# A graph network with routed experts on one core: the first group's layers, the last third layer and the last two expert blocks in another order

## The chip, the cores and the metric

The kernel runs on one core of a Trainium2 chip. The metric is the time of one execution on the device, in microseconds; smaller is better.

## What is computed

64 graphs of 128 nodes with 128 features share one adjacency matrix. A normalised copy of the input passes three graph layers, whose weighting is the adjacency squared entry by entry, and is added to the input. Of that sum a normalised copy passes a layer of eight experts, of which each node takes the one with the highest gate value, and is added again. Cut to what matters:

```python
def gnn(x, adj, W1, W2, W3):
    conv = lambda x, W: einsum('nm,bmh->bnh', adj * adj, einsum('bnf,fh->bnh', x, W))
    return conv(relu(conv(relu(conv(x, W1)), W2)), W3)        # 128 -> 256 -> 512 -> 128

def ffn(h, gate_w, gate_b, w1, b1, w2, b2):                   # E = 8 experts, F = 512
    x = h.reshape(T, D)                                       # T = 8192, D = 128
    probs = softmax(x @ gate_w + gate_b); idx = argmax(probs); prb = probs[idx]
    pos = (cumsum(one_hot(idx)) * one_hot(idx)).sum(-1) - 1   # place in its expert's queue
    kept = pos < C                                            # C = 1280
    buf[idx, pos] = x                                         # dropped where not kept
    y = relu(buf @ w1 + b1) @ w2 + b2
    return nan_to_num(y[idx, min(pos, C - 1)] * prb * kept, nan=0, posinf=1e4, neginf=-1e4)

x = x + gnn(layernorm(x), adj, W1, W2, W3)
x = x + ffn(layernorm(x), gate_w, gate_b, w1, b1, w2, b2)
```

## The kernel before

The kernel is five programs written out by hand, one for each engine (SyncE L267, GpSimd L371, ScalarE L469, VectorE L659, TensorE L1133). Each engine runs its instructions in the order of the code, and semaphores are the only thing that ties them together. What stands late in one engine's program therefore waits for all that stands ahead of it there.

**Groups.** The 64 graphs are 16 groups of four. A group passes the layers a (normalised rows times the adjacency, L1167), b (first weights and ReLU, L1178), c (adjacency again, L1192), d (second weights, four chunks, L1139 to L1143), e (third weights), a turning of e's result by transposes (L1228) and f (adjacency and residual). Layers b, d, e, f and the experts' first layer multiply float32 numbers as three products of two rounded parts each: ScalarE makes the high part (L472), VectorE the low part, which is the number less its high part (L665), and `split` runs high by high, low by high, and, behind a wait for the moving operand's low part, high by low. The function `step(i)` of every engine holds d and e of group i, a to c of group i + 1, and the gate of group i - 1. Ahead of step 0 stands the first group's beginning: a, b and c of group 0, a of group 1, and the weights' splitting. Filler products of the identity (`keep_clock`, L1145) stand between them on TensorE: 8, 4, 4 and 3 calls of two instructions each.

**Gate.** `gate_t` transposes the normalised rows, `gate_logits` multiplies them with the gate's weights, `route` on VectorE picks the expert, `gate_counts` counts places, and GpSimd scatters each row with its index and probability into the table `slots` by four indirect transfers a group. For some groups the gate's weights stand in three bfloat16 parts, `gate_3`, which VectorE makes by six small operations in `rest_of_start` (L940 to L949).

**Experts.** 80 tiles of 128 slots form 21 blocks: 0 to 3 are the first slots of two experts each, 4 to 18 have four tiles of one expert, 19 and 20 two. A block is loaded from `slots` to `taken`, normalised to `xe` (`norm`, L958), transposed on TensorE (`transposes`, L1303), split to `xe_h` and `xe_l`, multiplied (`hidden`, `experts_out`), and finished by VectorE in pairs of tiles: six operations (`finish`, L995 to L1008) that cut infinities, clear NaN, cast the row numbers and add the residual. GpSimd then stores each tile by an indirect transfer to the output (`results`, L456). It drains behind blocks 7 and 14 (L464), and every engine drains at the program's end (L85). The first block is started in the last step (i = 15), between the products of the last e.

Of the kernel before, what the change touches and what calls it, by code (L numbers as in the profile page):

```python
# [25 lines left out]
P = 128  # L26
# [20 lines left out]
def adj_gnn_moe_kernel(nc, x, adj, gnn_w1, gnn_w2, gnn_w3, gate_w, gate_b, w1, b1, w2, b2, out):  # L47
# [37 lines left out]
    with ctx:  # L85
# [121 lines left out]
        a_done, ax_h_set, ax_l_set = sem("a_done"), sem("ax_h_set"), sem("ax_l_set")  # L207
        b_done, h1_set = sem("b_done"), sem("h1_set")
# [19 lines left out]
        y_cut_set, y_inf_set, y_fixed = sem("y_cut_set"), sem("y_inf_set"), sem("y_fixed")  # L228

# [22 lines left out]
        def y_place(n, h):  # L252

            at = halves_before(n) + h
            if n < 2:
                return ps_y[n], 2 * h * P
            return (ps_s, *ps_y)[(at - halves_before(2)) % 3], 0

# [113 lines left out]
        def _(pool):  # L372
# [75 lines left out]
            def results(n):  # L448
# [4 lines left out]
                for h in halves(n):  # L453
                    pool.wait_ge(res_set, halves_before(n) + h + 1)
                    for t in range(2 * h, 2 * h + 2):
# [14 lines left out]
        def _(act):  # L470
# [9 lines left out]
            act.wait_ge(gw1_in, 16)  # L480
            high(gw1_h[:, :], gw1[:, :], w_high)
            act.wait_ge(at_done, 1)
            high(at_f[:, :], ps_f[:, 0:P], at_split)
            high(at_h[:, :], ps_f[:, 0:P], at_split)

# [61 lines left out]
            act.wait_ge(gw3_in, 16)  # L547
            high(gw3_h[:, :, :], gw3[:, :, :], w_high)

# [19 lines left out]
            def times_prob(n, t):  # L569
# [6 lines left out]
                if t % 2:  # L576
                    op.then_inc(y_set, 1)
# [12 lines left out]
            def step(i):  # L590
# [5 lines left out]
                if not first and not last:  # L596
                    layer_a(i + 1)
                layer_d(i, 2)
# [7 lines left out]
                if last:  # L606
                    xe_high(0)
# [4 lines left out]
                if i - 1 >= THIRDS:  # L612
# [47 lines left out]
        def _(dve):  # L660
# [58 lines left out]
            v.tensor_tensor(adj_sq[:, :], adj_sb[:, :], adj_sb[:, :], ALU.mult).then_inc(sq_done, 1)  # L719
            dve.wait_ge(gw1_in, 16)  # L720
            dve.wait_ge(w_high, 1)
            low(gw1_l[:, :], gw1[:, :], gw1_h[:, :], w_low)
            ln1_apply(0)
            dve.wait_ge(at_split, 2)
            low(at_l[:, :], at_f[:, :], at_h[:, :], at_split)
            ln1_sums(1)
# [72 lines left out]
            def route(g):  # L799
                first_back = g == NG - BACK  # L800
# [4 lines left out]
                if first_back:  # L805
# [5 lines left out]
                                ).then_inc(below_set, 1)  # L811
                dve.wait_ge(below_set, g + 1)
# [105 lines left out]
            layer_a(0)  # L918
            ln1_stats(1)
            dve.wait_ge(gw2_in, 16)  # L920
            for j in range(J1):
                dve.wait_ge(w_high, 2 + j)
                low(gw2_l[:, j, :], gw2[:, j, :], gw2_h[:, j, :], w_low)
            ln1_apply(1)
            layer_c(0)
            layer_a(1)

            def rest_of_start():
# [6 lines left out]
                ln1_sums(2)  # L935
                ln1_stats(2)

# [52 lines left out]
            def finish(n, h, between=None):  # L990

                at = halves_before(n) + h + 1
                r, yy, t = taken[n % RING], y[n % YR], slice(2 * h, 2 * h + 2)
# [16 lines left out]
            def step(i):  # L1010
# [19 lines left out]
                if slots:  # L1030
                    slot_third(g - 1)
                if first:
                    rest_of_start()
                if not first and not last:
                    layer_a(i + 1)
# [16 lines left out]
                if last:  # L1052
                    norm(0)
                    xe_low(0)
                if 3 <= i < 3 + E:
# [19 lines left out]
                elif not first:  # L1075
# [8 lines left out]
                if last:  # L1084
                    norm(1)
                layer_e(i)
# [42 lines left out]
            for h in halves(NB - 1):  # L1129
# [4 lines left out]
        def _(pe):  # L1134
# [24 lines left out]
            def layer_a(g):  # L1159
# [4 lines left out]
                for j in range(GB):  # L1164
                    if g == 0:
                        pe.wait_ge(xn_set, j + 1)
                    op = mm(ps_a[:, j * P:(j + 1) * P], xn[:, j, :], at_f[:, :], start=True, stop=True)  # L1167
                op.then_inc(a_done, 1)

            def layer_b(g, graphs=range(GB)):  # L1170

                if 0 in graphs:
# [23 lines left out]
            def layer_d(g, k, halves=range(J1)):  # L1196
# [4 lines left out]
                for c in halves:  # L1201
                    if k == 0:
# [28 lines left out]
            def layer_f(g):  # L1231


                if g > 0:
                    pe.wait_ge(x1_set, g)
                pe.wait_ge(u_h_set, g + 1)
# [106 lines left out]
            layer_a(0)  # L1343
# [6 lines left out]
            layer_a(1)  # L1350
            pe.wait_ge(small_in, 48)
            nc.tensor.transpose(ps_s[:, 0:E * FC], b1_in[:, :], ident[0:E * FC, 0:E * FC]).then_inc(b1_done, 1)

            pe.wait_ge(w_low, 1 + J1)
            pe.wait_ge(w_high, 1 + J1)
            pe.wait_ge(at_split, 3)

            def step(i):
# [6 lines left out]
                if not first and not last:  # L1365
# [3 lines left out]
                if last:  # L1369
# [83 lines left out]
```

## Time and profile before

| what | value |
|---|---|
| median of three runs | 404.87 us (403.10 to 404.96) |
| the profiled execution | 402.11 us, its span 400.4 us |
| TensorE busy | 385.1 us (96%), 2661 instructions |
| TensorE weight loads | 339.5 us (85%) |
| VectorE busy | 310.1 us (77%) |
| ScalarE busy | 260.5 us (65%) |
| GpSimd busy | 181.5 us (45%) |

The profile shows one execution; times in it count from the start of its span, and 1.71 us of the execution lie outside the span. A row of a timeline gives the start, the busy time, the engine, the line of the code and the operation; a bracket gives how long the engine was idle before and what released it. Equal instructions in a row are merged, with their count behind an x. Matmuls are pipelined, so one starts before the one ahead has ended: the step from start to start is what one costs, and the busy time of a single one is longer.

### The profile page before, as it was taken

The numbers are of one execution on the slowest core, as the hardware profiler recorded it, in microseconds if no ns is written. First come the engines' busy times: TensorE is split into PE (matmuls) and PEld (weight loads), VectorE is DVE, ScalarE is ACT, GpSimd is POOL, SyncE is SP. The second block draws the span as 40 slices with busy tenths as digits, with TensorE's granted clock in tenths as the row PEclk, the third lists the DMA queues.
The fourth block names the chain that finished last, engine by engine and source line by source line (L and its number), as shares of the span: only waits on it lengthen the run. The fifth ranks groups of instructions, "written<-read, shape, count | busy, mean of one in ns | idle before, by whom it ended". The sixth has DMA issues, their size and how long they took to land. (4 is left out here: it accounts for less than half of the span.)

```text
span 400.4 us, 7762 instructions
## 1 busy us (share of the span) xinstructions
PE 385.1 (96%) x2661; PEld 339.5 (85%) x2661; DVE 310.1 (77%) x1158; ACT 260.5 (65%) x553; POOL 181.5 (45%) x191
## 2 busy tenths in 40 slices
PE   7999999999999999999999998999999999999990
PEld 6888888888888888888888877999799999989890
DVE  5677977987897898897887776779786777676772
ACT  3566476567567567567557433566888888788760
POOL 2221244334334425435434450357777366655665
PEclk9999999999999999999999998999999999999996
DMA  7961524424423423330320206105312132311001
GB/s 225 348 228 54 154 85 133 133 65 123 138 74 108 139 84 96 88 98 22 88 63 12 61 21 162 31 12 140 107 47 67 32 83 60 103 47 34 4 16 40
DMA packets 50200, 36.27 MB, mean 91 GB/s; under 512 B 4644, under 2 KB 44554, under 8 KB 50160
## 3 DMA queue, kind: packets, MB, share of 16 engines
q1 hardware_dynamic: 39216, 25.98, 22.1%
q0 software_dynamic: 4608, 6.64, 5.2%
q10 hardware_dynamic: 6336, 3.15, 2.6%
q8 instruction: 21, 0.34, 0.4%
q14 instruction: 19, 0.16, 0.1%
HBM read 19.52 MB, written 19.17 MB: 97 GB/s over the span
## 5 line engine op out<-in xcount | busy, mean ns | idle before, releaser
L456 POOL DMA_INDIRECT out<-y,res_row x80 | 81.4, 1017 | 43.8 <-issue 27.3
L413 POOL DMA_INDIRECT slots<-row,slot_no x64 | 64.6, 1010 | 38.6 <-DVE slot_no L888 17.6
L505 ACT ACTIVATE h_h<-bank 128x512 fp32r<-128x512 f32 x64 | 38.3, 598 | 60.0 <-PE bank L1143 60.0
L1338 PE MATMUL bank<-w_sb,hid 128*128 128x128 f32 x640 | 76.1, 276 | 0.1
L1338 PEld LDWEIGHTS bank<-w_sb,hid 128*128 128x128 f32 x640 | 73.6, 192 | 0.7 <-ACT hid L585 0.5
L585 ACT ACTIVATE hid<-bank,b_t 128x512 f32<-128x512 f32 (+1 forms) x100 | 55.9, 602 | 19.2 <-PE bank L1143 18.9
L1139 PE MATMUL bank<-ah_h,gw_h 128*128 128x512 f32 x128 | 53.6, 418 | 0.3 <-DVE h_l L735 0.2
L420 POOL TENSOR_TENSOR row<-ve,minus_half 128x4 f32<-128x4 f32 x16 | 16.3, 1021 | 77.8 <-DVE ve L775 77.7
L1140 PE MATMUL bank<-ah_h,gw_l 128*128 128x512 f32 x128 | 50.6, 395 | 0.0
L1143 PE MATMUL bank<-ah_l,gw_h 128*128 128x512 f32 x128 | 50.5, 395 | 0.0
L735 DVE SCALAR_TENSOR_TENSOR h_l<-bank,h_h 128x512 fp32r<-128x512 f32 x64 | 43.5, 681 | 2.2 <-ACT h_h L505 2.2
L386 POOL TENSOR_TENSOR rstd<-ve,minus_half 128x4 f32<-128x4 f32 x16 | 16.9, 1056 | 54.2 <-DVE ve L696 51.0
L1139 PE MATMUL bank<-xe_h,w_h 128*128 128x512 f32 (+1 forms) x100 | 37.5, 375 | 0.1
L1143 PE MATMUL bank<-xe_l,w_h 128*128 128x512 f32 (+1 forms) x100 | 35.5, 355 | 0.5 <-DVE xe_l L665 0.5
L1140 PE MATMUL bank<-xe_h,w_l 128*128 128x512 f32 (+1 forms) x100 | 35.4, 354 | 0.0
L1192 PE MATMUL bank<-at_f,h 128*128 128x128 f32 x256 | 34.8, 280 | 0.0
L1192 PEld LDWEIGHTS bank<-at_f,h 128*128 128x128 f32 x256 | 31.1, 192 | 0.1
L988 DVE TENSOR_TENSOR y_bias<-bank,b_sb 128x256 f32<-128x256 f32 x40 | 16.5, 421 | 18.6 <-PE bank L1338 18.5
L1143 PEld LDWEIGHTS bank<-ah_l,gw_h 128*128 128x128 f32 x128 | 24.0, 188 | 7.8 <-DVE ah_l L665 2.1
L574 ACT ACTIVATE y<-y_bias,taken 128x128 f32<-128x128 f32 x80 | 29.1, 391 | 2.2 <-DVE y_bias L988 2.0
L565 ACT ACTIVATE xe<-taken 128x128 f32<-128x128 f32 x60 | 24.9, 483 | 7.7 <-DVE taken L972 7.7
L472 ACT ACTIVATE ah_h<-bank 128x512 fp32r<-128x512 f32 x32 | 19.2, 599 | 15.5 <-PE bank L1192 15.5
(150 smaller groups left out, 899.4 us busy)
## 6 DMA issues: line engine op xcount, KB each, us to landing
slots<-no_row SPq DMA_DIRECT2D x4, 1320.0 KB, 8.5
row<-in_x SPq DMA_DIRECT2D x16, 256.0 KB, 3.0
out<-row SPq DMA_DIRECT2D x16, 256.0 KB, 2.4
taken<-slots SPq DMA_DIRECT2D x15, 264.0 KB, 2.9
xin<-in_x ACTq DMA_DIRECT2D x12, 256.0 KB, 2.6
w_in<-in_L_ffn_w SPq DMA_DIRECT2D x8, 256.0 KB, 3.7
w_sb<-in_L_ffn_w SPq DMA_DIRECT2D x8, 256.0 KB, 3.9
taken<-slots SPq DMA_DIRECT2D x10, 132.0 KB, 2.7
```

Source lines behind the costliest of these rows:

```text
L413: nc.gpsimd.indirect_dma_start(out=slots, out_offset=bass.IndirectOffsetOnAxis(slot_no[g % ROWS][:, j:j + 1], 0), in_=row[g % ROWS][:, j, ...
L456: nc.gpsimd.indirect_dma_start(out=out_rows, out_offset=bass.IndirectOffsetOnAxis(res_row[n % YR][:, t:t + 1], 0), in_=y[n % YR][:, t, :], ...
L505: nc.scalar.activation(h2_h[:, k, :], ps_d[k % 2][:, :], ACT.Relu).then_inc(h2_h_set, 1)
L565: op = nc.scalar.activation(xe[:, t, :], r[:, t, 0:D], ACT.Identity, bias=r[:, t, ROW_MEAN:ROW_MEAN + 1], scale=r[:, t, ROW_RSTD:ROW_RSTD ...
L574: op = nc.scalar.activation(y[n % YR][:, t, :], y_bias[n % 2][:, t, :], ACT.Copy, scale=taken[n % RING][:, t, ROW_PROB:ROW_PROB + 1])
L585: nc.scalar.activation(hid[:, k, cols], ps_h[k][:, cols], ACT.Relu, bias=b1_t[:, e * FC + k:e * FC + k + 1]).then_inc(hid_set, 1)
L735: v.scalar_tensor_tensor(h2_l[:, k, :], ps_d[k % 2][:, :], 0.0, h2_h[:, k, :].bitcast(F32), ALU.max, ALU.subtract).then_inc(h2_l_set, 1)
L1139: mm(ps, stat_h, mov_h, start=start, stop=False)
L1140: mm(ps, stat_l, mov_h, start=False, stop=False)
L1143: return mm(ps, stat_h, mov_l, start=False, stop=stop)
L1192: op = mm(ps_b[c][:, j * P:(j + 1) * P], h1[:, j, c * P:(c + 1) * P], at_f[:, :], start=True, stop=True)
L1338: op = mm(dst, hid[:, k, t * P:(t + 1) * P], w2_sb[:, e, k, :], start=k == 0 and t == 2 * half and col == 0, stop=k == FC - 1 and t == 2 * ...
```

## The change

Four parts.

1. **First group.** Layer a of group 0 is made in two halves of two graphs, in two PSUM banks with semaphores of their own, and its conversion and layer b follow half by half. On ScalarE the adjacency's copies come ahead of the first weights, and the second weights' two halves stand around layer b; the third weights and layer a of group 1 move into step 0. On VectorE the rows of group 0 come ahead of the first weights' low part, those of group 1 behind layer c, the adjacency's low part goes to the end of `rest_of_start`, and `gate_3` is made late in step 0 by `gate_parts`. On TensorE layer a of group 1 and a transpose of biases move into step 0, layer d of group 0 waits for each half of its weights, and the fillers are 8, 4, 2 and 1.
2. **Last step.** The first block's transposes stand behind all of e; logits come earlier, the turning ahead of the hidden layer. ScalarE and VectorE follow, with `route` in two parts around the low part of `xe`.
3. **Last two blocks.** They are finished, and released to GpSimd, tile by tile.
4. **Drains.** GpSimd drains behind blocks 6, 11 and 16 in place of 7 and 14.

On VectorE, the first group before; `xn` are the normalised rows, `ax` is layer a's result, `ah` layer c's, `gw1` and `gw2` are weights, and `_l` marks low parts:

```order
L665 TENSOR_TENSOR gw1_l<-gw1,gw1_h 128x256
L704 TENSOR_SCALAR xn<-xin0,mv1,rstd1 128x128 x4
L665 TENSOR_TENSOR at_l<-at_f,at_h 128x128
L681 BN_STATS stat1<-xin1 128x6 x4
L665 TENSOR_TENSOR ax_l<-bank0,ax_h 128x512
L693 BN_AGGR mv1<-stat1 128x2 x4
L696 TENSOR_SCALAR ve1<-mv1 128x4
L665 TENSOR_TENSOR gw2_l<-gw2,gw2_h 128x512 x2
L704 TENSOR_SCALAR xn<-xin1,mv1,rstd1 128x128 x4
L665 TENSOR_TENSOR ah_l<-bank1,ah_h 128x512
L665 TENSOR_TENSOR ah_l<-bank2,ah_h 128x512
```

and after:

```order
L721 TENSOR_SCALAR xn<-xin0,mv1,rstd1 128x128 x4
L682 TENSOR_TENSOR gw1_l<-gw1,gw1_h 128x256
L682 TENSOR_TENSOR ax_l<-bank0,ax_h 128x256
L682 TENSOR_TENSOR ax_l<-bank3,ax_h 128x256
L698 BN_STATS stat1<-xin1 128x6 x4
L710 BN_AGGR mv1<-stat1 128x2 x4
L713 TENSOR_SCALAR ve1<-mv1 128x4
L682 TENSOR_TENSOR gw2_l<-gw2,gw2_h 128x512 x2
L682 TENSOR_TENSOR ah_l<-bank1,ah_h 128x512
L682 TENSOR_TENSOR ah_l<-bank2,ah_h 128x512
L721 TENSOR_SCALAR xn<-xin1,mv1,rstd1 128x128 x4
```

The low part of layer a's result is now in two halves of 256 columns, `at_l` is gone from here, and the rows of group 1 (`xin1`) stand behind both low parts of layer c.

On VectorE, the end of step 0 before, from the statistics of group 3's rows to the first residual (`row0<-row0,bank6`):

```order
L681 BN_STATS stat1<-xin1 128x6 x4
L693 BN_AGGR mv1<-stat1 128x2 x4
L696 TENSOR_SCALAR ve1<-mv1 128x4
L665 TENSOR_TENSOR ah_l<-bank1,ah_h 128x512
L665 TENSOR_TENSOR u_l<-bank5,u_h 128x512
L665 TENSOR_TENSOR ah_l<-bank2,ah_h 128x512
L756 TENSOR_TENSOR row0<-row0,bank6 128x4x128
```

and after, with the six operations that make `gate_3`:

```order
L682 TENSOR_TENSOR ah_l<-bank1,ah_h 128x512
L973 COPY gate_full<-gate_sb 128x8
L974 TENSOR_SCALAR gate_full<-gate_bb,ident 128x8
L976 CAST gate_3<-gate_full 128x2x8
L978 TENSOR_TENSOR gate_rest_sb<-gate_full,gate_3 128x16
L980 CAST gate_3<-gate_rest_sb 128x2x8
L982 TENSOR_TENSOR gate_3<-gate_rest_sb,gate_3 128x2x8
L682 TENSOR_TENSOR u_l<-bank5,u_h 128x512
L682 TENSOR_TENSOR ah_l<-bank2,ah_h 128x512
L770 TENSOR_TENSOR row0<-row0,bank6 128x4x128
```

The six operations now stand between the first low part of group 1's layer c (`ah_l<-bank1`) and the low part of u.

On TensorE, the last step before, from the third chunk of e (`bank5<-h2`) to the first block's hidden layer (`bank1<-xe`):

```order
L1140 MATMUL bank5<-h2_h,gw3_l 128x512
L1143 MATMUL bank5<-h2_l,gw3_h 128x512
L1303 MATMUL bank0<-ident,xe 128x128 x4
L1270 MATMUL bank7<-chosen0,ones 128x8
L1281 MATMUL bank7<-gate_sb,xn2_t 128x8 x4
L1139 MATMUL bank5<-h2_h,gw3_h 128x512
L1140 MATMUL bank5<-h2_h,gw3_l 128x512
L1143 MATMUL bank5<-h2_l,gw3_h 128x512
L1139 MATMUL bank1<-xe_h,w1_h 128x256
```

and after:

```order
L1178 MATMUL bank5<-h2_h,gw3_l 128x512
L1181 MATMUL bank5<-h2_l,gw3_h 128x512
L1325 MATMUL bank7<-chosen0,ones 128x8
L1336 MATMUL bank7<-gate_sb,xn2_t 128x8 x4
L1177 MATMUL bank5<-h2_h,gw3_h 128x512
L1178 MATMUL bank5<-h2_h,gw3_l 128x512
L1181 MATMUL bank5<-h2_l,gw3_h 128x512
L1358 MATMUL bank0<-ident,xe 128x128 x4
L1281 MATMUL bank5<-ident,u_t 128x128 x4
L1177 MATMUL bank1<-xe_h,w1_h 128x256
```

The transposes of `xe` have gone behind the logits and the last chunk of e, and the turning (`ident,u_t`), which stood behind the first piece of the hidden layer, now stands ahead of it.

The diff, cut:

```diff
+        first_a = [(slice(0, HALF), ps_a, a_half_done, ax_half_h_set, ax_half_l_set),
+                   (slice(HALF, W), ps_d[0], a_done, ax_h_set, ax_l_set)]
...
+        def parts(n):
+            if n < NB - 2:
+                return [slice(2 * h, 2 * h + 2) for h in halves(n)]
+            return [slice(t, t + 1) for t in range(TILES[n])]
...
             for n in range(NB):
                 results(n)
-                if n in (7, 14):
+                if n in (6, 11, 16):
                     nc.gpsimd.drain()
...
-            layer_a(0)
+            for cols, bank, done, high_set, _ in first_a:
+                act.wait_ge(done, 1)
+                high(ax_h[:, cols], bank[:, cols], high_set)
             act.wait_ge(gw2_in, 16)
-            for j in range(J1):
-                high(gw2_h[:, j, :], gw2[:, j, :], w_high)
+            high(gw2_h[:, 0, :], gw2[:, 0, :], w_high)
             layer_b(0)
+            high(gw2_h[:, 1, :], gw2[:, 1, :], w_high)
             layer_c(0)
-            layer_a(1)
...
                 layer_e(i)
...
                 if last:
+                    xe_high(0)
+                    gate_exp(i - 1)
+                layer_e_turned(i)
+                if last:
                     act.wait_ge(b1_set, 1)
                     hidden(0, 0)
-                layer_e_turned(i)
...
                 if last:
                     norm(0)
+                    route_begin(g)
                     xe_low(0)
+                    route_end(g)
+                    route_prob(g)
...
                 if last:
                     norm(1)
+                if first:
+                    gate_parts()
                 layer_e(i)
...
-                for h in halves(n - 1):
+                for h in range(len(parts(n - 1))):
                     finish(n - 1, h, (lambda: xe_low(n + 1)) if n == NB - 2 and h == 1 else None)
...
-            layer_a(0)
-            keep_clock(ps_e, 4)
+            layer_a_first()
+            keep_clock(ps_e, 2)
             pe.wait_ge(w_high, 1)
             pe.wait_ge(w_low, 1)
-            layer_b(0)
-            keep_clock(ps_e, 3)
+            layer_b(0, range(GB // 2))
+            layer_b(0, range(GB // 2, GB))
+            keep_clock(ps_e, 1)
             layer_c(0)
-            layer_a(1)
...
-                if not first and not last:
+                if first:
+                    pe.wait_ge(small_in, 48)
+                    nc.tensor.transpose(ps_s[:, 0:E * FC], b1_in[:, :], ident[0:E * FC, 0:E * FC]).then_inc(b1_done, 1)
+                if not last:
                     layer_a(i + 1)
...
                     layer_e(i, range(1, 3))
-                    pe.wait_ge(xn2_t_set, i - THIRDS)
-                    transposes(0)
                     gate_logits(i - 1)
                     layer_e(i, range(3, J2))
+                    transposes(0)
+                    layer_e_turned(i)
                     hidden(0, 0)
-                    layer_e_turned(i)
                     gate_counts(i - 1)
```

## Rows read from the trace of the kernel before

**Rows 1.** TensorE's timeline, first 18 us: start, busy us, engine, line, operation, [idle before <-releaser].

```profile
7.00 1.13 PE L1167 MATMUL bank<-at_f,xn 128*128 128x128 f32 x8 [0.45 <-DVE xn L704]
...
9.64 0.36 PE L1178 MATMUL bank<-gw_h,ax_h 128*128 128x256 f32 x1 [0.61 <-DVE ax_l L665]
...
11.14 0.83 PE L1149 MATMUL bank<-ident 128*128 128x128 f32 x6
...
11.80 1.95 PE L1192 MATMUL bank<-at_f,h 128*128 128x128 f32 x16
...
13.59 1.06 PE L1167 MATMUL bank<-at_f,xn 128*128 128x128 f32 x8
...
14.75 0.50 PE L1139 MATMUL bank<-ah_h,gw_h 128*128 128x512 f32 x1
...
17.83 0.50 PE L1139 MATMUL bank<-ah_h,gw_h 128*128 128x512 f32 x1
```

**Rows 2.** Timeline of ScalarE in the same stretch.

```profile
5.44 0.42 ACT L472 ACTIVATE gw_h<-gw 128x256 fp32r<-128x256 f32 x1 [3.37 <-DMA gw<-in_L_gnn_W]
...
10.63 1.31 ACT L495 ACTIVATE h<-bank 128x512 f32<-128x512 f32 x2 [0.82 <-PE bank L1180]
```

**Rows 3.** Timelines of VectorE and TensorE, 21 to 29 us.

```profile
21.18 0.17 DVE L940 COPY gate_full<-gate_sb 128x8 f32<-128x8 f32 x1
...
22.24 1.28 DVE L735 SCALAR_TENSOR_TENSOR h_l<-bank,h_h 128x512 fp32r<-128x512 f32 x2
...
27.29 0.68 DVE L665 TENSOR_TENSOR u_l<-bank,u_h 128x512 fp32r<-128x512 f32 x1
...
28.43 0.40 PE L1143 MATMUL bank<-u_l,at_h 128*128 128x512 f32 x1
```

**Rows 4.** Stretches: us, busy us by engine, TensorE clock granted, DMA share, GB/s.

```profile
8.10:11.50 3.40, 2.79 (x25) 2.63 (x24) 2.67 (x10) 2.40 (x5) 1.44 (x2) 1.00 0.96 336
243.60:247.00 3.40, 1.70 (x16) 1.42 (x14) 1.22 (x5) 0.60 (x1) 0.00 (x0) 1.00 0.92 228
247.00:250.40 3.40, 3.40 (x15) 3.11 (x15) 3.12 (x15) 1.76 (x4) 0.00 (x0) 0.50 0.27 80
```

**Rows 5.** Timelines of TensorE, VectorE and ScalarE in the last step.

```profile
243.50 0.40 PE L1143 MATMUL bank<-h_l,gw_h 128*128 128x512 f32 x1
...
244.34 1.11 DVE L958 TENSOR_SCALAR xe<-taken 128x128 f32<-128x128 f32 x4 [1.62 <-DMA taken<-slots]
...
245.59 0.63 PE L1303 MATMUL bank<-ident,xe 128*128 128x128 f32 x4 [1.70 <-DVE xe L958]
...
246.26 0.60 ACT L472 ACTIVATE xe_h<-bank 128x512 fp32r<-128x512 f32 x1 [3.13 <-PE bank L1303]
...
246.89 0.69 DVE L665 TENSOR_TENSOR xe_l<-bank,xe_h 128x512 fp32r<-128x512 f32 x1 [1.44 <-ACT xe_h L472]
...
246.99 0.78 PE L1139 MATMUL bank<-h_h,gw_h 128*128 128x512 f32 x1
...
251.27 0.36 PE L1139 MATMUL bank<-xe_h,w_h 128*128 128x256 f32 x1
```

**Rows 6.** GpSimd's stores, VectorE's last sum, drains (by line: ns min/median/max).

```profile
321.77 0.97 POOL L456 DMA_INDIRECT out<-y,res_row  x1 [5.11 <-issue]
...
367.49 1.03 POOL L456 DMA_INDIRECT out<-y,res_row  x1 [3.20 <-issue]
...
386.42 0.97 POOL L456 DMA_INDIRECT out<-y,res_row  x1 [1.71 <-DVE y L1008]
...
395.89 0.97 POOL L456 DMA_INDIRECT out<-y,res_row  x1 [0.30 <-issue]
...
393.40 0.43 DVE L1008 TENSOR_TENSOR y<-y,taken 128x256 f32<-128x256 f32 x1
...
L464 POOLq DRAIN  x2: 4682/5634/6586, 314.4 to 362.0; - x2
...
L85 POOLq DRAIN  x1: 1680/1680/1680, 398.5 to 398.5; - x1
```

More of the change, by code:

```diff
@@ L257, in y_place, with parts_before @@
             return (ps_s, *ps_y)[(at - halves_before(2)) % 3], 0
+        def parts(n):
+            if n < NB - 2:
+                return [slice(2 * h, 2 * h + 2) for h in halves(n)]
+            return [slice(t, t + 1) for t in range(TILES[n])]
+        def parts_before(n):
+            return sum(len(parts(m)) for m in range(n))
         def spans(n):
@@ L452, in results @@
                         pool.wait_ge(x1_out[g % ROWS], 16 * uses(g, ROWS))
-                for h in halves(n):
-                    pool.wait_ge(res_set, halves_before(n) + h + 1)
-                    for t in range(2 * h, 2 * h + 2):
+                for h, part in enumerate(parts(n)):
+                    pool.wait_ge(res_set, parts_before(n) + h + 1)
+                    for t in range(part.start, part.stop):
                         nc.gpsimd.indirect_dma_start(
@@ L575, in times_prob @@
                                           scale=taken[n % RING][:, t, ROW_PROB:ROW_PROB + 1])
-                if t % 2:
+                if any(part.stop == t + 1 for part in parts(n)):
                     op.then_inc(y_set, 1)
@@ L611, in step @@
                     ln1_apply(i + 2)
-                if i - 1 >= THIRDS:
+                if i - 1 >= THIRDS and not last:
                     gate_exp(i - 1)
@@ L916, in slot_from_back @@
                     v.tensor_reduce(slot_no[g % ROWS][:, :], slot_hot[:, :, :], AX_X, ALU.add).then_inc(slot_set, 1)
[L918 removed]
+            for cols, bank, _, high_set, low_set in first_a:
+                dve.wait_ge(high_set, 1)
+                low(ax_l[:, cols], bank[:, cols], ax_h[:, cols], low_set)
+            ln1_sums(1)
+            dve.wait_ge(xn_set, GB)
             ln1_stats(1)
@@ L1031, in step @@
                     slot_third(g - 1)
+                if not last:
+                    layer_a(i + 1)
                 if first:
                     rest_of_start()
-                if not first and not last:
-                    layer_a(i + 1)
                 if slots:
@@ L1074, in step @@
                     route_chosen(g)
-                elif not first:
+                elif not first and not last:
                     route(g)
@@ L1128, in _ @@
                     norm(n + 2)
-            for h in halves(NB - 1):
+            for h in range(len(parts(NB - 1))):
                 finish(NB - 1, h)
@@ L1164, in layer_a, with layer_a_first @@
                 for j in range(GB):
-                    if g == 0:
-                        pe.wait_ge(xn_set, j + 1)
                     op = mm(ps_a[:, j * P:(j + 1) * P], xn[:, j, :], at_f[:, :], start=True, stop=True)
                 op.then_inc(a_done, 1)
-            def layer_b(g, graphs=range(GB)):
-                if 0 in graphs:
+            def layer_a_first():
+                for half, (_, bank, done, _, _) in enumerate(first_a):
+                    for j in range(2 * half, 2 * half + 2):
+                        pe.wait_ge(xn_set, j + 1)
+                        op = mm(bank[:, j * P:(j + 1) * P], xn[:, j, :], at_f[:, :], start=True, stop=True)
+                    op.then_inc(done, 1)
+            def layer_b(g, graphs=range(GB)):
+                if g == 0:
+                    _, _, _, high_set, low_set = first_a[graphs[0] // 2]
+                    pe.wait_ge(high_set, 1)
+                    pe.wait_ge(low_set, 1)
+                elif 0 in graphs:
                     pe.wait_ge(ax_h_set, g + 1)
@@ L1364, in step @@
                 layer_d(i, 1)
-                if not first and not last:
+                if first:
+                    pe.wait_ge(small_in, 48)
+                    nc.tensor.transpose(ps_s[:, 0:E * FC], b1_in[:, :], ident[0:E * FC, 0:E * FC]).then_inc(b1_done, 1)
+                if not last:
                     layer_a(i + 1)
```

46 lines of the change are left out of this document (26 added, 20 removed).

## The prediction

> **What bounds the kernel now.** I read the busy table of the page first: TensorE is busy 96% of the span, VectorE 77%, ScalarE 65%, GpSimd 45%. So only TensorE's few gaps, a lowered TensorE clock, and the two ends of the span, where TensorE is not the last word, can give time back. Then I read TensorE's timeline of the first 18 us beside ScalarE's and VectorE's [rows 1, 2], to see what each layer of the first group waits for; there no earlier group covers a wait. The view by stretches came next [rows 4]: 243.6 to 247.0 has TensorE busy for 1.70 of 3.40 us, and the stretch behind it ran at a granted clock of 0.50, that is 1.2 GHz. The timelines of that stretch show why TensorE idled [rows 5]: the first expert block's transposes stand third from last in the last third layer, and they wait for normalised rows that VectorE makes from 244.34 on, because the slots' rows land only then. Last I read GpSimd's end [rows 6]: from 386.42 its stores follow each other without a real gap to 396.86, and a drain of 1.68 us follows.
>
> **First group.** Layer a's eight products run from 7.00 [rows 1]; the first four are done at about 7.7, since eight take 1.13. The start at 7.00 does not move: the normalised rows that it waits for hang on GpSimd's reciprocal root, which the change leaves alone. A conversion of 128x256 costs ScalarE 0.42 [rows 2], and I take the same for VectorE's low part (0.43, the 128x256 subtraction's size in [rows 6]). So the first half is ready at 7.7 + 0.42 + 0.43 = 8.6 and layer b starts at about 8.7 instead of 9.64. Its twelve products take 1.50 (9.64 to 11.14, 0.125 each), so six are done, pipeline included, 0.95 after the start. ScalarE's ReLU (1.31 for two, [rows 2]) then hands over the first half at 10.35. Before, six fillers held layer c back to 11.80, though the first ReLU was done at about 11.2; now there are two, and c starts at 10.45. The second ReLU ends at 11.05, which costs c a wait of 0.2 to 0.4. c ends at about 12.5 instead of 13.59, and layer d's first product follows directly (before at 14.75), with two short waits of 0.1 to 0.2 for low parts. The transpose of the biases and layer a of group 1, 1.16 us (13.59 to 14.75), are moved into d and not saved. d's third chunk, which follows them now, comes at 16.8 instead of 17.83: **-1.05**.
>
> Of that a part goes back. The six little operations that split the gate's weights take VectorE 1.06 us (21.18 to 22.24, [rows 3]) where it had time; now they stand directly ahead of the low part of u, which ended at 27.97, while the product that needs it began at 28.43. The slack of 0.46 covers 0.46 of 1.06, plus hand-over: TensorE waits **+0.65**. Behind it queue the second low part of group 1's layer c, which TensorE needs three products later and gets just in time, and group 0's residual, which is not due soon. The moved stores of x and the clearing of slots on SyncE wait some 2 us longer for normalised rows and are needed much later; I cost them at nothing, and 2 us if that cover were missing. The net is **-0.4**, between -1.05 (the gate's operations find idle time) and 0 (c waits longer, or the first stall is larger).
>
> **Last step.** The last product before the gap starts at 243.50 [rows 5]; at 0.26 per 512 columns (twelve from 14.75 to 17.83, [rows 1]) the next can start at 243.76. Before, four transposes came next and waited until 245.59, an idle time of 1.70; transposes, the base product and the logits then took 1.40 (245.59 to 246.99), some 0.5 of it the transposes. Now the logits (0.9) and e's last three products (0.77) fill the gap to 245.43, and the transposes still start at 245.59, since VectorE's rows do not move (244.34 + 1.11, [rows 5]): a wait of 0.16. They end at 246.1. The turning of u waits for ScalarE's copy of e, 0.60 from about 245.57, so it starts at 246.2 (wait 0.1) and ends at 246.7. The hidden layer waits for the high part, 246.26 + 0.60 = 246.86 (wait 0.2), and its third product for the low part, 246.89 + 0.69 = 247.58 (wait 0.4); VectorE has the first half of the routing ahead of it, four small operations that end before 246.9. Ten products of 0.125 end at 248.9 and the counts at 249.0, where 251.27 stood: **-2.3**. It is made of 0.8 us less waiting (0.9 for 1.70) and of the half clock, 3.40 us at 0.50, 1.7 us of full work, less 0.2 that I can't place. All that follows (scatters, loads, blocks) is released by TensorE's work or sits well ahead of it, so I let it shift along. The bounds are -2.5 (the low part's wait is shorter) and -0.9 (the clock falls again).
>
> **The end.** Eight stores start from 386.42 to 395.89 [rows 6]; without longer gaps they go at 0.97 + 0.30 = 1.27, and the last would start at 395.31. Finishing single tiles lets the two last blocks' stores start when one tile is ready; the last tile is ready at about 394.2 against 393.83 for the pair, still a store ahead of its use. I take -0.4 of the possible -0.58. The last drain: time past GpSimd's last operation goes with the number of indirect transfers since the drain before. After 52 it ended at 320.99, 4.3 behind the last store (321.77 less 5.11); after 28 at 366.7, 2.4 behind (367.49 less 3.20); after 20 it took 1.68. That is 0.083, 0.086 and 0.084 each. Now 12 stand behind the last drain, so 1.0: -0.65. The drains themselves fall on blocks 6, 11 and 16 with 48, 20 and 20 transfers: 4.0, 1.7 and 1.7. The third, with its restart of about 0.8 (4.3 against 5.11), costs GpSimd 2.5 where it waited 1.94 for VectorE, half a microsecond late, which the wait of 1.71 ahead of 386.42 swallows. The sum is **-1.05**, between 0 and -1.25.
>
> A row and a rule of the skill meet here. A VectorE addition of 128x256 took 0.43 us [rows 6]. The Trainium skill (VectorE: DVE Perf Modes, "The TRN2 errata — SBUF-src ops pay a fixed extra latency per instruction") says that each instruction pays a fixed cost whatever its size, and its formula for a float32 addition gives 0.424 us for 256 columns, which the row bears out; by it two halves cost more than the whole, which speaks against tile by tile. By that rule the end would lose about 0.35 instead of winning 0.4 if GpSimd waited for VectorE there.
>
> **Sum.** -0.4 - 2.3 - 1.05 = -3.75. The profiled execution of 402.11 would become 398.4, its span of 400.4 some 396.6. The runs' median is 404.87, 2.76 above the profiled one, and the same subtraction gives **401.1**.
>
> **Rivals.** First, the clock falls again. There remain four waits (0.16, 0.1, 0.2, 0.4) in a stretch where one of 1.70 was followed by 0.50. Against it: 8.10 to 11.50 was granted 1.00 with a gap of 0.61 in it [rows 1, 4]. A fall costs 1.7 less the waits it absorbs, 1.3 to 1.4: 402.4. Second, the end stays: GpSimd turns from an issue-bound chain into one that waits for VectorE's now twice as many operations, six for each tile, or the third drain lasts like the first (5.11), 3.2 late, of which 1.7 is swallowed. For it speaks that the pair's result was ready only 0.8 before its store; against it the gapless stores. The end's 1.05 is lost: 402.2. Both together: 403.5. Third, the gate's operations hide after all, if VectorE reaches them before the low part ahead of them is released: 400.5. The fourth is on the other side. The change takes fillers away at the start and adds the wait at the first residual; if the clock falls there as it fell at 247.0, at the start, at that wait and in the last step, each costs up to 1.7: -3.75 + 5.1 gives 406.2, and 407.9 if one lasts for two such stretches. It decides from the point where the falls' cost passes 3.75, so from three falls on; before, with a gap of 0.61, the start kept 1.00, and the gaps there get shorter.
>
> **How the numbers follow.** Chances: forecast 0.46, clock falls again 0.22, end stays 0.09, both 0.10, gate hidden 0.07, slower 0.06. The range: the bounds together reach -4.8, 400.1, and the runs scatter by 0.9 about their middle, so 399.2 below; above it takes in the clock and the end, each alone, and stops at 403.4 just short of both. A measurement here tells about 0.5%, 2.0 us, from no change: faster means under 402.85. The forecast, the gate case and most of the clock's and the end's cases lie there, 0.76; both together, the tails and the milder falls give 0.20 for the same; 0.04 of the slower case passes 406.9.
>
> **What would show it.** Right: layer b's first product near 8.7 and d's third chunk near 16.8; a wait of about 0.65 of TensorE at the third product of the first residual, named for VectorE's u_l; the second piece of the first block near 249.0 less 0.4, and no stretch of 0.50 there; the final drain near 1.0 us and GpSimd's last eight stores at 1.27. Wrong: a granted clock near 0.50 in a stretch about 245 to 249 or in the first 30 us; a GpSimd idle time named for VectorE ahead of the last stores; or a total that stands still though these places moved, which would mean that a later wait, such as a block's load, took the gain.

## The result and the profile after

The changed kernel takes 398.92 us (median of four, 398.87 to 399.03); the kernel before, measured beside it, 404.03 (four, 403.10 to 404.96). The ratio is 0.9874, interval 0.9843 to 0.9905: faster by 1.3%. The forecast was 401.1 with a range from 399.2 to 403.4, so the sign was right and the time fell 0.28 below the range. The profiled execution moved from 402.11 to 398.96, its span from 400.4 to 397.2: -3.2, where the steps had summed to -3.75. So the trace moved a little less than forecast, and the medians, with -5.1, a good deal more. That gap is the case's main lesson.

TensorE's timeline, first 18 us, after; it answers to [rows 1]:

```profile
7.01 1.13 PE L1211 MATMUL bank<-at_f,xn 128*128 128x128 f32 x8 [0.45 <-DVE xn L721]
8.72 0.36 PE L1227 MATMUL bank<-gw_h,ax_h 128*128 128x256 f32 x1
10.42 2.23 PE L1241 MATMUL bank<-at_f,h 128*128 128x128 f32 x16
12.54 0.47 PE L1177 MATMUL bank<-ah_h,gw_h 128*128 128x512 f32 x1
16.99 0.48 PE L1177 MATMUL bank<-ah_h,gw_h 128*128 128x512 f32 x1
```

Layer b starts at 8.72 (forecast 8.7), c at 10.42 (10.45), d at 12.54 (12.5), d's third chunk at 16.99 (16.8), where it stood at 17.83: 0.84 gained. The same timelines at the first residual, which answer to [rows 3], TensorE and then VectorE:

```profile
28.21 0.50 PE L1181 MATMUL bank<-u_l,at_h 128*128 128x512 f32 x1 [0.56 <-DVE u_l L682]
```

```profile
26.42 0.16 DVE L973 COPY gate_full<-gate_sb 128x8 f32<-128x8 f32 x1
27.47 0.68 DVE L682 TENSOR_TENSOR u_l<-bank,u_h 128x512 fp32r<-128x512 f32 x1
```

The gate's six operations stand ahead of u_l as forecast, and the product waits for it. It started at 28.43 before and at 28.21 now, so 0.62 of the gain is gone there; behind it the lead is 0.1, and in the last step TensorE is even 0.10 later than before (243.60 against 243.50 in [rows 5]). As an order of work the first group's part is worth nothing.

The last step after, TensorE, VectorE, and the two stretches of [rows 4] (behind the busy times of the engines stand the granted clock, the DMA share and GB/s):

```profile
243.60 0.40 PE L1181 MATMUL bank<-h_l,gw_h 128*128 128x512 f32 x1
...
243.88 1.04 PE L1336 MATMUL bank<-gate_sb,xn_t 128*128 128x8 f32 x8
...
245.56 0.60 PE L1358 MATMUL bank<-ident,xe 128*128 128x128 f32 x4
246.40 0.66 PE L1281 MATMUL bank<-ident,u_t 128*128 128x128 f32 x4 [0.24 <-ACT u_t L524]
246.99 0.36 PE L1177 MATMUL bank<-xe_h,w_h 128*128 128x256 f32 x1
...
247.62 0.39 PE L1181 MATMUL bank<-xe_l,w_h 128*128 128x256 f32 x1 [0.16 <-DVE xe_l L682]
...
249.03 0.37 PE L1177 MATMUL bank<-xe_h,w_h 128*128 128x256 f32 x1
```

```profile
243.13 1.12 DVE L991 TENSOR_SCALAR xe<-taken 128x128 f32<-128x128 f32 x4 [0.31 <-DMA taken<-slots]
```

```profile
243.60:247.00 3.40, 3.16 (x23) 2.36 (x21) 1.41 (x8) 1.20 (x3) 0.00 (x0) 1.00 0.97 256
247.00:250.40 3.40, 3.24 (x28) 2.98 (x28) 3.23 (x13) 2.89 (x8) 0.00 (x0) 1.00 0.23 68
```

The second piece of the first block starts at 249.03 for 251.27, and from the last product of e's third chunk (243.60 for 243.50) the step takes 5.43 for 7.77: -2.34, forecast -2.3, at a granted clock of 1.00. But one row is not as forecast: VectorE gets the block's rows at 243.13, not at 244.34, 1.2 earlier, although the change moves nothing that the load waits for: it is issued at 240.30, for 240.19 before.

GpSimd's stores and its last drain, which answer to [rows 6]; the first row is the store behind the third drain:

```profile
378.47 0.97 POOL L471 DMA_INDIRECT out<-y,res_row  x1 [2.80 <-issue]
384.45 0.97 POOL L471 DMA_INDIRECT out<-y,res_row  x1 [0.96 <-DVE y L1041]
393.38 0.97 POOL L471 DMA_INDIRECT out<-y,res_row  x1 [0.30 <-issue]
```

```profile
L85 POOLq DRAIN  x1: 1027/1027/1027, 395.9 to 395.9; - x1
```

The eight last stores go at 1.28 (8.93 for seven steps; 9.47 before), and the drain takes 1.03 (forecast 1.0). The end is 0.96 nearer, forecast 1.05.

### The profile page after: what moved, and what is told of

The parts are those of the page before. It is cut to its first block and busy times, and to the rows that moved or that the text cites. A ratio compares the mean times of both kernels' runs of the same rounds, so it can differ in the third digit from the quotient of the medians.

```text
span 397.2 us, 7764 instructions
## 1 busy us (share of the span) xinstructions
PE 384.5 (97%) x2653; PEld 337.4 (85%) x2653; DVE 311.6 (78%) x1171; ACT 260.5 (66%) x554; POOL 181.1 (46%) x191
```

## The experiments

Two questions: why is the median of before 2 to 3 us above its profiled execution (404.87 of three runs, 404.03 of four, against 402.11) while the changed kernel's is not, and why do the first block's rows land earlier? Two theories stood for the first: the granted clock falls in some executions more than in others (clock theory), or a constant offset of runs outside the profile, as the prediction had it (offset theory).

**The last step alone.** The second part of the change on the kernel before, here TensorE:

```diff
-                    pe.wait_ge(xn2_t_set, i - THIRDS)
-                    transposes(0)
                     gate_logits(i - 1)
                     layer_e(i, range(3, J2))
-                    hidden(0, 0)
+                    transposes(0)
                     layer_e_turned(i)
+                    hidden(0, 0)
```

> The kernel before with the second part of the change alone (order of the last step). Clock theory: the scatter of the kernel before (403.1 to 405.0, its profiled execution 402.1) comes from the granted TensorE clock falling after the 1.70 us wait in the last step, for a longer or shorter time; with that wait filled the clock stays at 1.00, the profile gives 402.1 - 2.3 = 399.8, and all runs lie within 0.3 of that. Offset theory: runs outside the profiled one are 1 to 3 us longer for a reason that has nothing to do with this wait; then the runs give 401 to 402.7 and scatter as those of before. Third theory, the first group: it is there that before loses the time, and this kernel keeps the scatter.

Measured: 400.15 (12 runs, 399.84 to 401.22), the kernel before beside it 402.38 (29 runs, 400.44 to 405.17), ratio 0.9953 (0.9927 to 0.9978). The profile gave -2.1, no stretch at 0.50 ahead of TensorE's last product, and the scatter fell from 4.7 to 1.4, which is more than the 0.3 that the clock theory expected; all twelve runs were granted 0.990 to 0.994 on average, so what scatter is left is not the clock's. VectorE got the rows late here too, 4.35 after the issue of the load at 240.13, and the new order bore it:

```profile
244.48 1.11 DVE L969 TENSOR_SCALAR xe<-taken 128x128 f32<-128x128 f32 x4 [1.81 <-DMA taken<-slots]
```

**The wait filled.** No step is moved; seven filler calls stand where TensorE waits:

```diff
+                    pe.wait_ge(x1_set, NG - 1)
+                    keep_clock(ps_f, 7)
                     pe.wait_ge(xn2_t_set, i - THIRDS)
                     transposes(0)
```

> The kernel before in its own order, with seven filler calls (14 products of the identity, 0.112 us each by the first fillers, 1.57 us) in the 1.70 us wait ahead of the first block's transposes. No step comes earlier. Clock theory: no stretch of granted clock 0.50 behind it, 1.6 us less than the profiled execution of before (about 400.5), scatter under 0.3. Rival, the wait itself: what the last step cost was the waiting and not the clock; the time stays at 402 to 405 and the stretch of 0.50 stays too, or goes without the time following.

TensorE's timeline and the stretches:

```profile
244.02 1.72 PE L1149 MATMUL bank<-ident 128*128 128x128 f32 x14
246.11 0.63 PE L1303 MATMUL bank<-ident,xe 128*128 128x128 f32 x4 [0.37 <-DVE xe L958]
```

```profile
243.60:247.00 3.40, 3.03 (x26) 2.77 (x24) 1.12 (x4) 0.23 (x1) 0.00 (x0) 1.00 0.92 225
247.00:250.40 3.40, 3.40 (x30) 3.25 (x30) 2.72 (x13) 2.02 (x6) 0.00 (x0) 1.00 0.40 115
```

The clock stays at 1.00 and the scatter is 1.2 (401.42 to 402.61). But the median is 402.16: the expected 1.6 did not come. In the last step itself TensorE gained 1.3 on the profile before (0.28 behind it at 243, 1.03 ahead at 252). At 274 it was still 0.93 ahead, at 281 no longer. There block 4's rows were late: their load is issued once the last scatter has landed, 1.28 after GpSimd's part of it ended in the trace before (271.64 to 272.92), and here 2.22 after (270.72 to 272.94). So this does not speak for the rival, that the clock does not matter: the gain came and was lost again at another place.

**The last step undone.** The changed kernel, but with the last step as before on all engines, here TensorE:

```diff
-                    gate_logits(i - 1)
-                    layer_e(i, range(3, J2))
+                    pe.wait_ge(xn2_t_set, i - THIRDS)
                     transposes(0)
-                    layer_e_turned(i)
+                    gate_logits(i - 1)
+                    layer_e(i, range(3, J2))
                     hidden(0, 0)
+                    layer_e_turned(i)
```

> The changed kernel with its last step in the order of before. Clock theory: the profile comes back by 2.3 to about 401.3, the runs scatter over 1 to 3 us above that, and a stretch near 0.50 stands behind the wait again. Offset theory or first-group theory: the runs come back by 2.3 and stay within 0.3 of each other.

Measured: 398.66 (six runs, 398.38 to 398.92), no slower than with the new order. The clock theory's own expectation failed. The wait is 0.90 here, because the rows come 3.39 after the issue (243.46):

```profile
244.72 0.63 PE L1354 MATMUL bank<-ident,xe 128*128 128x128 f32 x4 [0.90 <-DVE xe L990]
```

So something in the rest of the change brings the rows earlier, and it is this that saves the last step.

**The kernel before once more.**

> The kernel before once more, unchanged, to see what its longer executions look like. Clock theory: executions of 404 to 405 have a lower mean granted clock than 0.987, by about 0.004 for each 1.7 us more (3.4 us of half clock in 400), and the stretch at 0.50 behind 247 is longer. Offset theory: longer executions at the same clock.

Measured: 401.89 (12 runs, 400.59 to 404.39). Its profiled execution (402.91) has the rows 4.52 after the issue, a wait of 2.08, and again one stretch at half clock. The 102 times of the kernel before in all runs behind the first result lie in three heaps: 38 about 401.0, 32 about 402.5, 32 about 404.3. The granted clock of each execution, averaged over its span, goes with the heap: 0.990 to 0.993 in the first (one run, of 401.81, has 0.989), 0.987 to 0.989 in the second, 0.983 to 0.985 in the third. That is the step of about 0.004 for 1.7 us which the clock theory expected, and the offset theory, longer executions at the same clock, is refuted. The changed kernel's runs have 0.991 to 0.993, as the first heap.

**What holds the load back.** The load lands in 32 pieces, 16 for each of its two transfers. In the executions with the old fillers so far 30 are there by 242.9 to 243.4, and the last one, in some the last two, comes 1.3 to 1.8 later. The view of DMA queues, 241.9 to 243.0, shows what else was moved then, before and after:

```profile
q1 hardware_dynamic: 474, 0.24, 80.2%
q8 instruction: 1, 0.02, 5.5%
```

```profile
q1 hardware_dynamic: 484, 0.24, 81.5%
```

Queue q8 reads code, one packet of 16 KB; the profile's page has 21 of them for 5322 TensorE products and weight loads, one for about every 253, from which I take it to be TensorE's code. In the profile before it starts at 242.01 and takes 0.97, amid the load's pieces; in the profile after it starts at 244.08, when they are there. The Trainium skill (Runtime: NRT & Kernel Launch, "Instruction fetch mechanics") says that each engine refills its code in blocks of 16 KiB, 256 instructions, over a DMA queue of its own, and that the cost of crossing from block to block is mostly hidden; size and count agree with the trace, and what follows is a place where the cost isn't hidden. The change takes out 8 filler products and 8 weight loads at the start, so each later block of code is due 16 instructions later in the work. That a reading amid the load holds its last pieces back, and that the change moved it away, is the **code theory**, and the next runs test it.

**Only the code moved.** 48 empty drains at TensorE's start in the kernel before; 16 in the changed one, with the old and the new last step:

```diff
+            for _ in range(48):
+                nc.tensor.drain()
             pe.wait_ge(consts, 2)
             keep_clock(ps_e, 8)
```

> The kernel before, nothing moved, with 48 empty drains ahead of TensorE's first product, where it waits 1.57 us for its constants anyway. They only move TensorE's later instructions in the code. Code theory: in all profiles of the order of before a piece of TensorE's code of 16 KB is read by DMA (queue q8, about every 256 TensorE instructions) at 241.8 to 242.9, on one of the 16 DMA engines that carry the first block's load, and holds the last of its 32 pieces back by 1.4 us; 48 instructions more bring that reading to about 236.5. Then the first block's rows land about 2.9 us after the load's issue instead of 4.2 to 4.5, the wait ahead of the transposes falls from 1.7 to some 0.5, no stretch is granted 0.50, and the runs lie within 0.5 of 399.9 (402.4 before). Rival, chance: the landing differs from run to run for another reason; the runs go on scattering between 400.4 and 405.

> The changed kernel with its last step in the order of before, and 16 empty drains at TensorE's start, about as many instructions as the fillers that the change took out (8 products, 8 weight loads). Code theory: the reading of code goes back from 247 to about 242, the first block lands 4.2 to 4.5 us after its issue, the wait of 1.7 is back, and the time rises from 398.7 to 400.5 to 403 with scatter. Rival: as without the drains, 398.7.

> The changed kernel with the same 16 empty drains. Code theory: the first block lands 1.3 us later too, but now the transposes are due only at 245.5 and wait 0.2 to 0.4 there; the time rises by 0.2 to 0.5 to 399.1 to 399.4, without scatter: this is what the new order of the last step is worth, by the difference to the same drains with the old order. Rival: no change, 398.9.

In the first, 402.72 (10 runs, 402.00 to 403.56) against 402.86 beside it, code is read at 238.57, ahead of the load, and VectorE gets the rows 2.85 after the issue at 242.46:

```profile
245.31 1.12 DVE L958 TENSOR_SCALAR xe<-taken 128x128 f32<-128x128 f32 x4 [0.33 <-DMA taken<-slots]
```

The wait is 0.43 and the clock stays at 1.00, as expected. The time is not. The drains delayed the start (the first product at 4.26 instead of 1.57, of which 2.25 stayed), which I had costed at nothing, and block 4's load was late as in the filled kernel, 2.31 behind the last scatter, with a reading of code at 271.38, just behind that scatter. In the filled kernel one stands at 270.85; the other 17 traces have no reading of code there, and all of them issue this load 1.27 or 1.28 behind the scatter. So, as far as the traces show, the filled kernel lost its gain to a reading of code.

In the second the reading comes at 240.47, not at 242 as expected, and catches the load's own issue, 2.07 for two instructions instead of 0.88 (SyncE's timeline, then TensorE's):

```profile
240.19 2.07 SPq L334 DMA_DIRECT2D taken<-slots  x2
```

```profile
245.44 0.63 PE L1356 MATMUL bank<-ident,xe 128*128 128x128 f32 x4 [1.55 <-DVE xe L990]
```

The rows come 3.99 after the issue. The time is 400.16 (399.48 to 401.68), 1.5 above the same order without drains. The profiled execution, at 399.58 one of the shorter ones, has no stretch at 0.50; two of the eight, 401.21 and 401.68, were granted 0.988 on average where the rest have 0.992 to 0.994, as the kernel before with one such stretch. With the new order and the same drains it is 399.32 (399.13 to 400.10), within what was expected. So the new order is worth 0.84 when the rows come late, and -0.26 when they come early (398.92 against 398.66).

**The fillers alone.** The cleanest test is the change's own cause by itself:

```diff
             layer_a(0)
-            keep_clock(ps_e, 4)
+            keep_clock(ps_e, 2)
...
-            keep_clock(ps_e, 3)
+            keep_clock(ps_e, 1)
```

> The kernel before with one part of the change alone: the fillers of the first group are 2 and 1 calls instead of 4 and 3 (8 products and 8 weight loads fewer in TensorE's code). Code theory: the reading of code that stood at 241.8 to 242.9 moves to 244 or later, the first block lands 2.8 to 3.4 us after its issue, the wait ahead of the transposes is 0.5 to 1.0, no stretch of 0.50, the runs scatter by less than 1 around 399.6 to 400.2 (402.5 before), which includes at most 0.5 that layer c gains by starting earlier. Rival: only layer c's 0.5, that is 402.0 with the three heaps of before.

Measured: 399.61 (nine runs, 399.41 to 400.00) against 402.31 beside it, ratio 0.9938 (0.9913 to 0.9964). Up to 243 TensorE is no earlier than before (+0.14). The code is read at 247.41, 5.4 later than in the profile before, the rows come 2.82 after the issue, the wait and the clock are:

```profile
244.40 0.63 PE L1303 MATMUL bank<-ident,xe 128*128 128x128 f32 x4 [0.37 <-DVE xe L958]
```

```profile
247.00:250.40 3.40, 3.40 (x32) 3.21 (x30) 2.84 (x13) 3.36 (x10) 0.00 (x0) 1.00 0.22 67
```

So taking out four filler calls gives 2.7 us by itself, and by moving code, not by the time of the fillers; the whole change stands only 0.7 lower. Why the reading moved by 5.4 is open: 16 instructions are about 2 us of work there, at two for each 0.23.

All 19 traces together: in the nine where code is read 1.7 to 2.3 behind the load's issue the rows come 4.1 to 4.5 after it, in the ten others 2.8 to 4.0, of which the 3.5 and the 4.0 are the two where the reading held up the issue. The trace does not name the DMA engine of a packet, so that the late pieces share theirs with the code is not shown.

**The three heaps.** Four more profiles of the kernel before, of one execution each, all with the same expectation:

> The kernel before, unchanged, profiled again. Its 60 times of the first two studies lie in three heaps, about 401.0, 402.6 and 404.3. Theory: none, one or two stretches of 3.41 us at granted clock 0.50, each 1.7 us; a profiled execution of about 404.3 has two such stretches ahead of the end, one of 401 has none. Rival: the heap at 404.3 is the first block's load landing later still, with one stretch.

Two were executions of 404.72 and 404.34. TensorE's waits were 2.0 and 1.9, and the half clock lasted twice as long. The first one's stretches:

```profile
243.30:246.70 3.40, 1.36 (x8) 0.87 (x7) 1.11 (x4) 0.31 (x1) 0.00 (x0) 1.00 0.79 201
246.70:250.10 3.40, 3.40 (x16) 3.14 (x14) 1.63 (x7) 0.83 (x2) 0.00 (x0) 0.50 0.61 172
250.10:253.50 3.40, 3.40 (x17) 3.30 (x17) 1.87 (x9) 2.45 (x5) 0.00 (x0) 0.50 0.01 2
```

The other two, 402.80 and 402.88, had one such stretch. So the heaps at 402.5 and 404.3 are one and two stretches of 3.4 us at 1.2 GHz. No trace fell on the heap at 401.0; that it has none follows from the step of 1.5 to 1.8 and from its granted clock, which is that of the kernels whose traces have none.

**The first group undone.** The changed kernel with the beginning of before:

> The changed kernel with the first group's beginning, its fillers among it, as before. By order of work this part is worth 0.1 (0.87 gained, 0.8 given back at the first residual), and with the fillers' 16 instructions back the reading of TensorE's code stands at about 242 again and holds the first block's load. Code theory: landing 4.2 to 4.5 us after the issue, the time 399.2 to 399.7 (the 400.15 of the last step alone less the end's 0.96, give or take the scatter of 1.3). Theory of the prediction: 399.0 to 399.3 with the landing as in the changed kernel.

399.16 (398.83 to 400.05). The code is read at 242.15 and the rows come 4.21 after the issue, as the code theory expected, which the time alone could not tell; the new order bears it. The whole first part, its code placement included, is worth 0.24 once the last step stands in the new order.

**The gate's operations.** In the changed kernel, behind the last low part of step 0:

```diff
-                if first:
-                    gate_parts()
                 layer_e(i)
                 if not last:
                     layer_c(i + 1, range(J1 - 1, J1))
+                if first:
+                    gate_parts()
```

> The changed kernel with the six small operations of the gate's weights behind group 1's last low part, at the very end of step 0, instead of ahead of the low part of u. The step of the prediction on trial: they cost TensorE 0.56 us of idle time at the first residual. By it the profile shows no wait for u_l there, the second group's first low part of layer d stands 0.7 earlier, and the time falls to about 398.2. Rival: the wait turns up again behind it, at the residual or the next group's layer d, and the time stays at 398.9.

398.53 (398.41 to 398.65): the wait at the residual is gone,

```profile
27.56 0.40 PE L1181 MATMUL bank<-u_l,at_h 128*128 128x512 f32 x1
```

and 0.39 of the expected 0.7 arrives. TensorE is 0.75 ahead behind the residual and 0.34 at 35 us; in step 1, where the rest is lost, the view of waits now has two for h_l, 0.4 together, instead of one of 0.2, which is half of the loss.

**The end, part by part.** First the drains behind blocks 7 and 14 again, then pairs of tiles again:

```diff
-                if n in (6, 11, 16):
+                if n in (7, 14):
```

```diff
-            if n < NB - 2:
+            if n < NB:
                 return [slice(2 * h, 2 * h + 2) for h in halves(n)]
```

> The changed kernel with GpSimd's drains behind blocks 7 and 14 again. By the prediction's term for the last drain: 20 stores stand behind it instead of 12, 0.084 us each, so the drain at the program's end takes 1.7 instead of 1.03 us and the time rises by 0.65 to about 399.6. Rival: the third drain also cost something ahead of the end, and the time rises by less.

> The changed kernel with its last two blocks finished in pairs of tiles again. By the prediction's term for the end (0.4 of at most 0.58): the last store starts 0.3 to 0.5 later, with gaps of 0.43 in place of 0.30 and one store of 1.23, and the time rises to about 399.3. Rival, the fixed cost of each VectorE instruction: pairs finish sooner and the time stays or falls.

With the old drains 399.20 (+0.28). The last drain takes 1.68 again, but the last chain of stores starts 0.32 earlier:

```profile
L85 POOLq DRAIN  x1: 1680/1680/1680, 395.6 to 395.6; - x1
```

```profile
384.13 0.97 POOL L471 DMA_INDIRECT out<-y,res_row  x1 [1.70 <-DVE y L1041]
```

So the rival held: the third drain costs 0.3 ahead of the end (from 281 to 380 TensorE is within 0.1 of the changed kernel). With pairs 399.77 (+0.85), twice what was expected, since GpSimd then waits for the last pair:

```profile
393.02 0.97 POOL L471 DMA_INDIRECT out<-y,res_row  x1 [0.95 <-DVE y L1041]
```

**The fastest.** The gate's operations late, and the last step in the order of before:

> The changed kernel with the gate's small operations at the end of step 0 and the last step in the order of before. If the last step's order is worth nothing where the code is read late, as 398.66 against 398.92 says, this gives 398.53 - 0.2 = 398.3 and is the fastest; if the reading of code or the wait of the transposes (0.87 there) costs something, it is slower than 398.53.

398.04 (397.87 to 398.31), the fastest of all, 0.9 under the changed kernel and clear of its runs, and 0.3 under what was expected. The wait ahead of the transposes is 0.36, its code being read at 247.05.

## Why the prediction failed where it did

- **The sum's base: the step that failed.** "404.87, 2.76 above the profiled one, and the same subtraction gives 401.1" took the distance of median and profile for a constant. It was the half clock: the profiled execution had one stretch, and the three runs of the median, 403.10 to 404.96, lie in the heaps with one and two. The changed kernel has none, so all of its runs stand where its profile stands. From the profile the steps gave 398.4; the runs gave 398.92. Three runs of a kernel with three heaps were also a poor draw: in the sets of 12 to 29 runs behind them its medians are 401.9 to 402.9. Against these the change is worth 3.0 to 3.9, not the 5.1 of the result.
- **Last step: -2.3 forecast, -2.34 measured, for half the reason.** The sum took "VectorE's rows do not move" from [rows 5]. They came 1.2 earlier, since a reading of code left the load's way. With early rows the old order is as fast (398.66); with late ones the new order is worth 2.1 in the profile of the kernel before. The -2.3 was the right price of a gap with a clock fall behind it, and two remedies were in the change, either of which was nearly enough (400.15 and 399.61 by themselves). The forecast saw one.
- **First group: -0.4 forecast, none measured.** The layers came where forecast, within 0.2. The gain was 0.84 to 0.87 instead of 1.05, the loss about 0.75 at the residual instead of 0.65, and some 0.2 was lost in later steps. No cause is shown for that, and it need not be the change: the filled kernel, whose code up to 243 is that of before, drifts by 0.3 from 35 to 239 us.
- **The end: -1.05 forecast, -0.96 measured, with both terms off.** The drain's 1.03 and its rule of 0.084 per transfer held, but the third drain was not swallowed (0.3). Tile by tile was worth 0.9 in the profile against 0.4. The fixed cost of small operations is there, as VectorE's timeline after shows, 0.29 for one tile's sum where a pair's took 0.43 [rows 6], but it costs nothing, since GpSimd's last stores follow each other at 0.30 of idle time and do not wait for VectorE: the rival that the end stays is refuted. The Trainium skill (VectorE: DVE Perf Modes, "The TRN2 errata — SBUF-src ops pay a fixed extra latency per instruction") has a formula that gives, as an estimate, 0.291 for 128 columns, and the trace agrees.

```profile
387.50 0.29 DVE L1041 TENSOR_TENSOR y<-y,taken 128x128 f32<-128x128 f32 x1
```

- **The clock rivals.** The clock did not fall in the changed kernel's profile ahead of TensorE's last product. The slower rival needed three falls; none came in the first 30 us.

## What to carry to other kernels

A profile is one execution. Before a sum is made against a median that stands well above it, look at what kind of stretch the longer executions have more of; a granted clock of 0.50 in the profile is a cost that other runs may pay twice. Wherever a step hangs on the last piece of a load, look for a reading of code among its pieces: adding or taking out a few instructions far ahead moves it, for better or worse, and an order that leaves the load a microsecond of slack bore it here either way. A drain that is added is not free because a wait stands behind it: price it where it stands, and not only by what it saves at the end.

## What the runs showed of the hardware

- A 16 KB piece of TensorE's code, read by DMA in 1.0 to 1.4 us, went with one or two of 32 pieces of a load that came 1.3 to 1.8 us behind the others (rows 4.1 to 4.5 us after the issue, nine traces, instead of 2.8 to 2.9, six traces; 3.1 and 3.4 in two more, for which no cause was found). It delayed the issue itself when it fell there (2.07 and 1.66 for 0.88), and a load that waits for a scatter by 0.9 to 1.0 when it fell just behind that scatter.
- An empty drain on TensorE is not free: 48 delayed its first product by 2.7 us, 16 by 0.4.
- Ahead of TensorE's last product half clock came in stretches of 3.4 or 6.8 us, in six traces, all of them behind a wait of 1.70 to 2.09 us in the last step; each 3.4 us cost about 1.7. Behind a wait of 1.55 there the clock stayed at 1.00 in the one trace.
